# Layer one of a fused transformer kernel: a new fixed order of work on every engine, and a new order of loads

**Profiler page.** One profiled execution on the slowest core, in us unless ns is written; L12 is line 12 of the kernel. 1 busy time (PEld: TensorE's weight loads), 2 busy tenths in 40 slices (PEclk: granted clock), 3 DMA queues, 4 the chain that ended last, 5 costly groups with the idle time before them and its releaser, 6 DMA issues. The chain is left out here.

```text
span 1490.5 us, 29121 instructions
## 1 busy us (share of the span) xinstructions
PE 1286.4 (86%) x8576; PEld 1067.9 (72%) x8576; DVE 825.6 (55%) x2217; ACT 830.5 (56%) x2120; POOL 641.8 (43%) x645
## 2 busy tenths in 40 slices
PE   5784899999999999999999995506999999999940
PEld 3552577777777777777777774505999999999940
DVE  3564355555555555455555552505777777777737
ACT  3434476666666666666666663205666666666610
POOL 3332776767667676676766751070000000000034
PEclk9796799999999999999999998557999999999975
DMA  8000211110111101111111110055666666666414
GB/s 290 1 1 17 89 51 43 37 46 25 50 36 42 41 30 50 36 42 36 35 50 36 28 30 21 1 185 178 213 213 204 197 201 218 200 207 215 137 58 123
DMA packets 117091, 138.37 MB, mean 93 GB/s; under 512 B 7488, under 2 KB 102464, under 8 KB 117056
## 3 DMA queue, kind: packets, MB, share of 16 engines
q1 hardware_dynamic: 113984, 129.55, 27.1%
q0 software_dynamic: 3072, 8.39, 1.7%
HBM read 119.30 MB, written 18.61 MB: 93 GB/s over the span
## 5 line engine op out<-in xcount | busy, mean ns | idle before, releaser
L982 DVE CUSTOM_DVE_ANT_0 ps<-ps,causal 128x256 f32<-128x256 f32 (+3 forms) x512 | 247.0, 510 | 216.9 <-PE ps L766 209.1
L853 ACT ACTIVATE probs<-ps,shift 128x256 f32<-128x256 f32 (+3 forms) x512 | 267.0, 529 | 131.4 <-DVE shift L982 123.9
L1543 POOL DMA_INDIRECT y<-expert_rows,slots x32 | 31.4, 981 | 435.6 <-PEq L1513 426.2
L1380 PE MATMUL ps<-rowsT_high,w_high 128*128 128x256 f32 x736 | 211.1, 287 | 4.5 <-DVE w_low L1471 4.5
L1380 PE MATMUL ps<-rowsT_low,w_high 128*128 128x256 f32 x736 | 209.3, 284 | 0.0
L1380 PE MATMUL ps<-rowsT_high,w_low 128*128 128x256 f32 x736 | 209.2, 284 | 0.0
L765 PE MATMUL ps<-k_high,q_parts 128*128 128x256 f32 (+3 forms) x512 | 183.0, 371 | 0.0
L788 PE MATMUL ps<-ident,probs 128*128 128x128 f32 x1280 | 181.3, 276 | 1.4 <-ACT probs L853 1.1
L1471 DVE TENSOR_TENSOR w_low<-w_raw,w_high 128x512 fp32r<-128x512 f32 x276 | 180.7, 685 | 0.0
L798 PE MATMUL ps<-probsT,v 128*64 128x256 f32 x1280 | 166.9, 389 | 0.9 <-DVE probsT L999 0.5
L788 PEld LDWEIGHTS ps<-ident,probs 128*128 128x128 f32 x1280 | 144.1, 141 | 27.6 <-issue 18.8
(11 more groups left out here) (188 smaller groups left out, 2708.6 us busy)
## 6 DMA issues: line engine op xcount, KB each, us to landing
w_raw<-in_w SPq DMA_DIRECT2D x69, 1024.0 KB, 4.9
scales<-row_scales SPq DMA_DIRECT2D x128, 128.0 KB, 3.2
wq_raw<-in_wq SPq DMA_DIRECT2D x32, 256.0 KB, 2.8
rows<-slot_rows SPq DMA_DIRECT2D x23, 256.0 KB, 4.9
expert_rows<-result SPq DMA_DIRECT2D x23, 256.0 KB, 4.8
slot_rows<-zeros SPq DMA_DIRECT2D x5, 1024.0 KB, 10.6
wkv_raw<-in_wkv SPq DMA_DIRECT2D x16, 256.0 KB, 2.7
x<-in_x SPq DMA_DIRECT2D x4, 512.0 KB, 6.4
```

Of the source, the lines that this page charges most:

```text
L853: act.activation(probs[:, u % 2, h, 0:n], ps[:, SCORES + h, 0:n], ACT.Exp, bias=shift[:, u % 2, h:h + 1], scale=-1.0, accum_out=total[:, p ...
L982: dve.tensor_tensor_reduce(bank, bank, causal[:, S - n:S], -float(HD) ** -0.5, -NEG, ALU.add, ALU.min, shift[:, u % 2, h:h + 1]).then_inc( ...
L1380: last = pe.matmul(ps[:, UP + m % 4, at:at + BLK], parts[x][a][:, par, c, m * P:(m + 1) * P], rowsT[b][:, par, c * BLK:(c + 1) * BLK], sta ...
```

**Timings so far.**

| what | us |
|---|---|
| median of 3 runs | 1492.43 (1491.32 to 1493.85) |
| the profiled execution, its own time | 1492.56 |
| its span in the trace | 1490.5 |
| TensorE busy, whole span | 1286.4 (86%) |
| VectorE busy | 825.6 (55%) |
| ScalarE busy | 830.5 (56%) |
| GpSimd busy | 641.8 (43%) |

**Task.**

```python
x = x + _layernorm(_L0_attn_ref(_layernorm(x)))       # linear attention, "layer one"
x = x + _layernorm(_L0_ffn_ref(_layernorm(x)))        # softmax attention (32 heads), then 8 experts, top 2

def _L0_attn_ref(X, W_in, b_in, W_out, b_out):
    Q, K, V = split(X @ W_in.T + b_in, 3)
    Q, K = rope(Q, 128), rope(K, 128)                 # the first half of the features is rotated
    A = jnp.sum(K / norm(K) * V, axis=-2)             # one row of 256 per sequence: the "state"
    return (A[:, None, :] * Q) @ W_out.T + b_out + X
```

**Change tried.** The arithmetic of layer one stays the same. What changes is the order in which each engine's instructions stand in its program, some waits that go with it, and the order of the loads. The loops over b become flat lists; TensorE's list goes on to k and v of sequence b + 1, and to the first of b + 2, before y of b is complete (b = 0, 1). The statistics' scratch tile gets a slot of its own for each use. The second sequence of x is loaded between the weights, and k and v of the first sequence wait for winT and kvbias alone. make_y is issued in halves, and turn_q is cut into three pieces on GpSimd. Left out below: make_y's halves (the loop over t becomes a parameter `half`), and turn_xn's and turn_zn's dropped waits, which now stand in the list itself.

```diff
         zn = sb("zn", [P, TS, D])
-        stats = sb("stats1", [P, TS, 6])
+        stats = sb("stats1", [P, 3, B, TS, 6])
         NORMS =
...
+        first_loads = [
+            (winT[:], dram["winT"].rearrange("(c p) n -> p c n", p=P)),
+            (kvbias[:], dram["b_in"][:, D:3 * D].to_broadcast([P, 2 * D])),
+        ]
         loads = [
-            (kvbias[:], dram["b_in"][:, D:3 * D].to_broadcast([P, 2 * D])),
             (wswT[:], dram["wswT"].rearrange("(c p) n -> p c n", p=P)),
             (qbias[:], dram["qbias"]),
+            (cos_ch[:], dram["cos_ch"]),
+            (sin_ch[:], dram["sin_ch"]),
             (cos_tok[:], dram["cos_tok"].rearrange("(t p) n -> p t n", p=P)),
             (sin_tok[:], dram["sin_tok"].rearrange("(t p) n -> p t n", p=P)),
-            (cos_ch[:], dram["cos_ch"]),
-            (sin_ch[:], dram["sin_ch"]),
+            (outbias[:], dram["b_out"].to_broadcast([P, D])),
             (woutT[:], dram["woutT"].rearrange("(c p) n -> p c n", p=P)),
-            (outbias[:], dram["b_out"].to_broadcast([P, D])),
             (ln1[:], dram["ln1"]),
...
-            sp.dma_start(winT[:], dram["winT"].rearrange("(c p) n -> p c n", p=P)).then_inc(win_loaded, 16)
-            for dst, src in loads:
+            for dst, src in first_loads:
+                sp.dma_start(dst, src).then_inc(win_loaded, 16)
+            for dst, src in loads[:4]:
                 sp.dma_start(dst, src).then_inc(weights_loaded, 16)
-            for b in range(1, B):
+            sp.dma_start(x[:, 1], xd[1]).then_inc(x_loaded[1], 16)
+            for dst, src in loads[4:]:
+                sp.dma_start(dst, src).then_inc(weights_loaded, 16)
+            for b in range(2, B):
                 sp.dma_start(x[:, b], xd[b]).then_inc(x_loaded[b], 16)
...
         def _(pe):
             def turn_xn(b):
                 pe.wait_ge(xn_ready, b + 1)
-                if b:
-                    pe.wait_ge(xnT_ready, b)
-                if b >= 3:
-                    pe.wait_ge(hT_done, b - 2)
                 for c in range(DC):
                     for t in range(TS):
                         last = pe.transpose(ps[:, T_BANK + c, t * P:(t + 1) * P], xn[:, b % 2, t, c * P:(c + 1) * P], ident[:])
                 last.then_inc(xnT_in_psum, 1)
 
-            def project_kv(b):
-                pe.wait_ge(xnT_ready, b + 1)
-                for t in range(TS):
-                    n = b * TS + t
-                    if n >= 2:
-                        pe.wait_ge(kv_taken, n - 1)
-                    for c in range(DC):
-                        last = pe.matmul(ps[:, KV_BANK + n % 2, :], xnT[:, b % 2, c, t * P:(t + 1) * P], winT[:, c, D:3 * D],
-                                         start=(c == 0), stop=(c == DC - 1))
-                    last.then_inc(kv_in_psum, 1)
-
-            def project_q(b):
-                for i in range(DC + 1):
-                    n = b * (DC + 1) + i
-                    if n >= 2:
-                        pe.wait_ge(q_taken, n - 1)
-                    for c in range(DC):
-                        w = wswT[:, c, :] if i == 1 else winT[:, c, 0:P] if i == 0 else winT[:, c, P:2 * P]
-                        last = pe.matmul(ps[:, Q_BANK + n % 2, :], w, xnT[:, b % 2, c, :], start=(c == 0), stop=(c == DC - 1))
-                    last.then_inc(q_in_psum, 1)
+            def project_kv(b, t):
+                n = b * TS + t
+                if t == 0:
+                    pe.wait_ge(xnT_ready, b + 1)
+                if n >= 2:
+                    pe.wait_ge(kv_taken, n - 1)
+                for c in range(DC):
+                    last = pe.matmul(ps[:, KV_BANK + n % 2, :], xnT[:, b % 2, c, t * P:(t + 1) * P], winT[:, c, D:3 * D],
+                                     start=(c == 0), stop=(c == DC - 1))
+                last.then_inc(kv_in_psum, 1)
+
+            def project_q(b, i):
+                n = b * (DC + 1) + i
+                if i == 0:
+                    pe.wait_ge(xnT_ready, b + 1)
+                if n >= 2:
+                    pe.wait_ge(q_taken, n - 1)
+                for c in range(DC):
+                    w = wswT[:, c, :] if i == 1 else winT[:, c, 0:P] if i == 0 else winT[:, c, P:2 * P]
+                    last = pe.matmul(ps[:, Q_BANK + n % 2, :], w, xnT[:, b % 2, c, :], start=(c == 0), stop=(c == DC - 1))
+                last.then_inc(q_in_psum, 1)
 
             def make_state(b):
                 pe.wait_ge(kvprod_ready, 2 * b + 2)
...
             pe.wait_ge(ident_loaded, 16)
             turn_xn(0)
-            pe.wait_ge(win_loaded, 16)
+            pe.wait_ge(win_loaded, 32)
+            project_kv(0, 0)
+            project_q(0, 0)
+            project_kv(0, 1)
+            project_kv(0, 2)
+            project_kv(0, 3)
+            pe.wait_ge(xnT_ready, 1)
+            turn_xn(1)
             pe.wait_ge(weights_loaded, 16 * len(loads))
-            for b in range(B):
-                project_kv(b)
-                if b + 1 < B:
-                    turn_xn(b + 1)
-                project_q(b)
-                if b:
-                    turn_zn(b - 1)
-                make_state(b)
-                make_y(b)
-            turn_zn(B - 1)
+            project_q(0, 1)
+            project_kv(1, 0)
+            project_kv(1, 1)
+            pe.wait_ge(xnT_ready, 2)
+            turn_xn(2)
+            project_kv(1, 2)
+            project_q(0, 2)
+            make_state(0)
+            project_q(1, 0)
+            project_kv(1, 3)
+            make_y(0, 0)
+            project_kv(2, 0)
+            make_y(0, 1)
+            project_q(1, 1)
+            make_state(1)
+            project_kv(2, 1)
+            pe.wait_ge(xnT_ready, 3)
+            turn_xn(3)
+            project_kv(2, 2)
+            project_q(1, 2)
+            project_kv(2, 3)
+            project_kv(3, 0)
+            make_y(1, 0)
+            make_y(1, 1)
+            project_kv(3, 1)
+            project_q(2, 0)
+            pe.wait_ge(xnT_ready, 4)
+            turn_zn(0)
+            project_q(2, 1)
+            project_q(2, 2)
+            make_state(2)
+            project_kv(3, 2)
+            project_kv(3, 3)
+            make_y(2, 0)
+            make_y(2, 1)
+            project_q(3, 0)
+            project_q(3, 1)
+            make_state(3)
+            project_q(3, 2)
+            pe.wait_ge(hT_done, 1)
+            turn_zn(1)
+            make_y(3, 0)
+            make_y(3, 1)
+            pe.wait_ge(hT_done, 2)
+            turn_zn(2)
+            pe.wait_ge(hT_done, 3)
+            turn_zn(3)
...
             def take_xnT(b):
                 act.wait_ge(xnT_in_psum, b + 1)
+                if b >= 2:
+                    act.wait_ge(kv_in_psum, (b - 1) * TS)
+                    act.wait_ge(q_in_psum, (b - 1) * (DC + 1))
...
             def take_q(b, i):
-                if b:
+                if b and i < 2:
                     act.wait_ge(q_turned, b)
+                if b >= 2 and i == 2:
+                    act.wait_ge(y_in_psum, 2 * (b - 1))
...
             def scale_wout(b):
                 act.wait_ge(state_taken, b + 1)
+                if b:
+                    act.wait_ge(y_in_psum, 2 * b)
...
             act.wait_ge(weights_loaded, 16 * len(loads))
-            for b in range(B):
-                square_k(b, 0)
-                if b:
-                    deviation("y", b - 1)
-                square_k(b, 1)
-                if b == 0:
-                    deviation("x", 1)
-                square_k(b, 2)
-                if b == 0:
-                    normalise_x(1)
-                else:
-                    deviation("x1", b - 1)
-                square_k(b, 3)
-                norm_k(b)
-                if b + 1 < B:
-                    take_xnT(b + 1)
-                take_q(b, 0)
-                if b + 2 < B:
-                    deviation("x", b + 2)
-                take_q(b, 1)
-                if b:
-                    make_zn(b - 1)
-                take_q(b, 2)
-                if b:
-                    high_hT(b - 1)
-                scale_wout(b)
-                if b:
-                    make_z(b - 1)
-                if b + 2 < B:
-                    normalise_x(b + 2)
-            deviation("y", B - 1)
-            deviation("x1", B - 1)
-            make_zn(B - 1)
-            make_z(B - 1)
-            high_hT(B - 1)
+            take_q(0, 0)
+            deviation("x", 2)
+            square_k(0, 1)
+            normalise_x(1)
+            normalise_x(2)
+            take_xnT(1)
+            take_q(0, 1)
+            square_k(0, 2)
+            deviation("x", 3)
+            square_k(0, 3)
+            square_k(1, 0)
+            normalise_x(3)
+            square_k(1, 1)
+            norm_k(0)
+            square_k(1, 2)
+            take_xnT(2)
+            scale_wout(0)
+            take_q(0, 2)
+            take_q(1, 0)
+            square_k(1, 3)
+            norm_k(1)
+            square_k(2, 0)
+            take_q(1, 1)
```

(272 more changed lines are left out.)

**Outcome.** New time over old: 0.976, so faster.

| | before | after |
|---|---|---|
| median, all runs beside each other | 1493.14 us | 1456.99 us (1455.99 to 1458.74) |
| ratio | 1 | 0.976 (95% interval 0.9745 to 0.9776) |
| span of the profiled execution | 1490.5 us | 1455.2 us |
| first k and v product starts | 15.28 us | 13.69 us |
| last y taken out of PSUM (ends) | 131.08 us | 92.11 us |

Layer one ends 36.4 us earlier, and attention, the next block, starts 36.4 us earlier (first load issued at 109.15 instead of 145.56 us). Attention then took 782.1 instead of 780.7 us, with not one line of it changed.

A forecast was written before the change was run, and what follows sets the result against it. Dependence bounds layer one: start 13.5, TensorE 81 and stalls 9 give the last y at 103.5 us; tail 14.7 plus 4 ends it about 122, 23 earlier. One taken back: 22 less, 1470.5 us, range 1463 to 1479.

The forecast's parts named there:

- The opening: Start of layer one: k and v products start when their own weight is there, not all weights; at most 1.8 us back.
- What bounds the block before: Layer one, 15 to 137 us: dependence, sequences almost one after another; TensorE 28 us idle, some 18 us lost to slow clock.
- The work at full clock: TensorE in layer one, 15 to 137 us: 94.4 us busy at mean clock 0.81, about 76 us at full clock.
- 5 us for a low clock at the start: TensorE in layer one: its 76 us at full clock become about 81, as the clock stays low at first.
- 9 us of stalls: Layer one up to the last y: TensorE and VectorE, slowed partly by GpSimd, hold each other up; 9 us allowed.
- the 122.2 that the sum gave: End of layer one as forecast: last y taken at about 103.5 us, then the longer tail; about 122 us, 23 us earlier.
- The microsecond that I took back for later tables: Layer one: later loads of the table weights cost one microsecond, making the 23 us gain 22.
- A tail (the work behind the last y) longer by 4 us: End of layer one: 14.7 us behind the last y, plus 4 us because the sequence before is finished there too.
- The way to the other side: Layer one: late operands ahead of ready work, all gaps return, tail adds 4 us: 1496 us; chance of slower 0.02.

**Why the direction was right and the time too high.**

The measured kernel takes 1456.99 us, 36 us less than the 1493.14 of before; 1470.5 was forecast, with a range down to 1463. The main cause of the gain: with work of later sequences in every engine's list, TensorE is never starved between the first k and v product and the last y, and so runs at the granted clock 1.00 instead of 0.82. That stretch shrank from 115.8 to 78.4 us, 20.2 us by idle time that is gone and 17.2 us by less busy time, nearly all of it the same products at the higher clock (1 us is a turn of zn that moved behind the last y). The opening added 1.6 us, and a longer end took 2.6 us back.

- **What bounds the block before: right.** The prediction said dependence, with 28 us of TensorE's time idle and some 18 us lost to the slow clock. The 28 was read up to 137 us and holds 6 us behind the last y. Up to the last y 21.4 us were idle, and the busy time fell by 17.2 us in the new order, some 16 of it by the clock. A kernel in the old order, with unused products put into TensorE's waits, ended layer one 10.7 us earlier and took 1484.3 us: the clock costs time on the path, not only in the busy column. The Trainium skill, "TensorE: Matmul & The Clock Gate", section "What's actually happening", says that the slow state is the default and activity releases it; the filled kernel agrees, since y took 16.2 instead of 23.5 us there with nothing changed but what TensorE did before it.
- **The work at full clock, taken as 76 us: right to 1.6 us.** From first product to the last of y the new order takes 91.1 - 13.7 = 77.4 us, and in that lie the slow first products, 3.55 and 2.61 us from start to start against 1.72 each later, so 2.7 us. Without them and 0.3 us of idle time it is 74.4 us. One of the 1.6 us is the turn of zn that the 76 included and that now stands behind the last y.
- **5 us for a low clock at the start: right in kind, about half in size.** It was those 2.7 us.
- **9 us of stalls, because TensorE and VectorE would hold each other up: this is the step that failed.** TensorE was idle for 0.3 of those 77.4 us. I had compared two totals, 76 and 70 us of work, and concluded that two engines so close must collide. But VectorE's work between the first product and the last y taken was 64.9 us before and 57.9 after, so it had 20.5 us of slack in 78.4. Of its 70 us, 5.4 lay behind the last y already before; 2.6 more moved out of the stretch; and its instructions ran shorter by 4.4 us over the whole layer (74.4 before, 70.0 after), most of that in the product of the unrotated half of k and v, with 1058 ns in the mean before and 618 after. With four unused statistics instructions a sequence added on VectorE, 5.6 us in all, layer one ended at the same 108.65 us; with 6.9 us of products added on TensorE, it grew by 6.7 us, counted from behind the slow opening. So this term was the largest part of the miss, nearly two thirds: 8.7 of the 13.6 us by which the end of layer one came earlier than the 122.2 that the sum gave; 2.3 more were the clock, 1.6 the work, and 1.5 the longer tail, less 0.2 for the start at 13.7 and 0.3 between the last product and the taking of y.
- **The opening, 1.8 us at most for k and v products that no longer wait for all weights: right.** It was 1.6 us. With the old loads and the new lists the kernel took 1457.6 us and layer one ended 1.25 us later. The microsecond that I took back for later tables did not show: from the first k and v product to its end the layer took 95.0 us with the new loads and 94.8 with the old ones.
- **A tail (the work behind the last y) longer by 4 us: right in kind, 2.5 in size.** From the start of the last y taken to the end it is 17.2 us after and 14.7 before. Two sequences are finished there, and on VectorE the last step of the third (the low part of its turned zn) stands ahead of the scales of the fourth, as forecast.
- **The way to the other side, late operands ahead of ready work on in-order engines: not in this change.** A milder form showed in the old order. With only TensorE projecting two k and v tiles ahead, VectorE still took y first; TensorE waited 5.4 us for it, and the kernel took 1492.1 us, neither faster nor slower than before (ratio 1.0006, interval 0.9994 to 1.0018). With VectorE's list matched to it, the kernel took 1486.6 us and the layer 10 us less.

The product of the unrotated half of k and v, on VectorE, before and after (busy, mean ns of one):

```profile
L447 DVE TENSOR_TENSOR kvprod<-kv 128x256 f32<-128x256 f32 x8 | 8.5, 1058 | 0.0
```

```profile
L554 DVE TENSOR_TENSOR kvprod<-kv 128x256 f32<-128x256 f32 x8 | 4.9, 618 | 0.0
```

Single ones take from 0.42 to 1.5 us at one size, and the three longest of before stand beside a GpSimd instruction of 1.5 us each. The Trainium skill, "SBUF — State Buffer", section "Who interferes with whom", says that a VectorE instruction with two inputs in SBUF contends with a GpSimd instruction that reads SBUF. The trace is in line with it, but no run here changed that overlap alone, so whether and how much it made of VectorE's saving stays open.

TensorE's old list beside VectorE's new one was not run. By the lists it cannot run: VectorE would wait for a k and v tile of the next sequence, which TensorE makes only behind a state that needs VectorE's next product, and both would stand still. GpSimd's and ScalarE's new lists were not tried apart either. How the rest of the gain in layer one, some 25 us, divides between the lists is not shown.

**What to carry to other kernels.**

When an engine's gaps make its clock fall, idle time and clock are one saving: take the work of the stretch at full clock as the floor, and add a stall only for a wait that can be named, with two engines compared by their work up to the same event. Make a reorder on the producer's and the consumer's list together: here TensorE's half alone only moved the wait, and both halves took 10 us off. To learn which engine sets the pace, add a little useless work to each: here 6.9 us on one engine cost 6.7, and 5.6 us on another cost nothing.

**What the runs showed of the hardware that I had not expected.**

- The granted-clock column read 1.00 from 13.5 to 20 us in the kernel after, while four 512-column matmuls took 3.75 us there and 1.88 later. In the first microseconds of a trace the spacing of products is the better witness. How long those slow products lasted also varied with the same code: the second k and v tile started 6.2 us after the first in one kernel and 5.2 us in another.
- Attention took 780.6 to 785.1 us in eight profiled executions with no line of it changed, more than several of the differences measured here. It was 782.1 us in the kernel after and 785.1 us in the same kernel with more TensorE work in layer one, which made 3 of the 9 us between their medians. Its cause stays open.
